# The first layer norm on transposed tokens, its row sums halved on GpSimd, and a later first stack load

**Profiler page.** One profiled execution on the slowest core, in us unless ns is written; L12 is line 12 of the kernel. 1 busy time (PEld: TensorE's weight loads), 2 busy tenths in 40 slices (PEclk: granted clock), 3 DMA queues, 4 the chain that ended last, 5 costly groups with the idle time before them and its releaser, 6 DMA issues.

```text
span 2734.8 us, 48817 instructions
## 1 busy us (share of the span) xinstructions
PE 2517.2 (92%) x14346; PEld 1173.2 (43%) x14346; DVE 1858.3 (68%) x2146; ACT 1648.2 (60%) x3136; POOL 538.2 (20%) x629
## 2 busy tenths in 40 slices
PE   5999999999999999999999999489999999999994
PEld 2333333333333333333333333355555565555552
DVE  6788788788788788788778784145555555555562
ACT  1677777777777777777767777145544455444540
POOL 3211211211211211211211200022221222122220
PEclk7899999999999999999999999689999999999996
DMA  2132232232232232232232230004333342333323
GB/s 50 35 66 57 46 72 56 45 72 56 44 69 56 48 71 55 47 71 55 46 69 52 52 65 23 26 16 103 82 79 105 100 100 77 92 92 108 92 72 105
DMA packets 170802, 179.62 MB, mean 66 GB/s; under 512 B 36617, under 2 KB 137993, under 8 KB 170761
## 3 DMA queue, kind: packets, MB, share of 16 engines
q1 hardware_dynamic: 170760, 179.09, 28.8%
HBM read 67.81 MB, written 50.89 MB: 43 GB/s over the span
## 4 chain that ended last, share of the span: by engine, by line
PE 84%; ACT 6%; DVE 3%; issue 3%; DMA 2%; SPq 0%; POOL 0%; ACTq 0%; DVEq 0%; POOLq 0%
PE banks L1170 23%; PE banks L1182 19%; PE banks L1329 8%; PE banks L1316 6%; ACT probs L788 5%; PE banks L1340 4%; PE banks L1097 2%; PE banks L1283 2%; PE banks L1299 2%; PE banks L1270 2%; PE banks L1094 1%; PE banks L1086 1%; PE banks L1107 1%; PE banks L1121 1%; PE banks L1100 1%
## 5 line engine op out<-in xcount | busy, mean ns | idle before, releaser
L946 DVE TENSOR_REDUCE neg_max<-banks 128x1 f32<-128x1024 f32 x1024 | 1236.1, 1222 | 298.9 <-PE banks L1159 294.7
L788 ACT ACTIVATE probs<-banks 128x512 f32<-128x512 f32 x2048 | 1092.9, 599 | 405.3 <-PE banks L1170 402.2
L1170 PE MATMUL banks<-qs,ks 50*128 50x512 f32 x2048 | 790.9, 458 | 61.4 <-ACT probs L788 60.1
L1159 PE MATMUL banks<-ks,qs 48*128 48x512 f32 x2048 | 797.4, 466 | 14.1 <-DMA ks<-parts 10.4
L1170 PEld LDWEIGHTS banks<-qs,ks 50*128 50x128 f32 x2048 | 330.4, 188 | 744.3 <-ACT probs L788 428.2
L1182 PE MATMUL banks<-probs,v_ones 128*32 128x512 f32 x4096 | 562.3, 622 | 0.0
L1159 PEld LDWEIGHTS banks<-ks,qs 48*128 48x128 f32 x2048 | 334.3, 191 | 31.7 <-DVE neg_max L946 17.2
L1329 PE MATMUL banks<-probs,v_new 128*128 128x512 f32 x512 | 261.2, 609 | 0.0
L1316 PE MATMUL banks<-ks,qs 128*128 128x512 f32 x768 | 249.2, 436 | 2.9 <-DVE ks L1010 1.7
L1040 DVE TENSOR_REDUCE neg_max<-banks 128x1 f32<-128x1024 f32 x128 | 156.6, 1224 | 105.4 <-PE banks L1316 105.3
L627 POOL TENSOR_SCALAR v_ones<-v_new 128x256 f32<-128x256 f32 x64 | 26.4, 413 | 774.0 <-PE banks L1182 674.5
(11 more groups left out here) (175 smaller groups left out, 2521.7 us busy)
## 6 DMA issues: line engine op xcount, KB each, us to landing
qs<-parts SPq DMA_DIRECT2D x384, 64.0 KB, 2.3
ks<-parts SPq DMA_DIRECT2D x384, 64.0 KB, 2.3
up_dram<-centered SPq DMA_DIRECT2D x64, 256.0 KB, 3.2
z_h<-up_dram SPq DMA_DIRECT2D x64, 256.0 KB, 4.4
down_dram<-parts SPq DMA_DIRECT2D x128, 128.0 KB, 2.1
v_ones<-down_dram SPq DMA_DIRECT2D x32, 512.0 KB, 4.8
x_in<-in_x SPq DMA_DIRECT2D x16, 512.0 KB, 3.3
heads_out<-pv SPq DMA_DIRECT2D x256, 32.0 KB
```

Of the source, the lines that this page charges most:

```text
L788: nc.scalar.activation(probs[:, g % RING, q, :], banks[:, ring_bank(i, j), :], ACT.Exp, scale=SCALE0).then_inc(s_exp, 1)
L946: nc.vector.tensor_reduce(neg_max[:, p % 2, j, c:c + 1], banks[:, 2 * j:2 * j + 2, :].rearrange("n a m -> n (a m)"), AX_X, ALU.max, negate ...
L1159: ins = nc.tensor.matmul(banks[:, 2 * (t % 2) + k, :], qs[r:r + KROWS, p, c * P:(c + 1) * P], ks[r:r + KROWS, p, k * HALF:(k + 1) * HALF], ...
L1170: nc.tensor.matmul(bank, ks[r:r + KROWS + 2, p, c * P:(c + 1) * P], qs[r:r + KROWS + 2, p, k * HALF:(k + 1) * HALF], start=True, stop=True ...
```

**Old kernel.**

| what | value |
|---|---|
| median of 3 runs | 2734.71 us |
| the profiled execution | 2736.48 us, span 2734.8 us |
| granted TensorE clock, mean | 0.957 of full speed |
| busy in the span: PE, DVE, ACT, POOL | 92%, 68%, 60%, 20% |
| busy in 200 to 1700 us (first loop): PE, DVE, ACT, POOL | 1443.19, 1187.70, 1104.69, 278.68 us |
| chain that ended last, by engine | PE 84%, ACT 6%, DVE 3% |
| first element: first square on POOL, first q matmul, first score matmul | at 12.82, 28.10, 45.13 us |

**Reference program.**

```python
# layer 0, for each batch element: 1024 tokens of 128 channels
x_flat = x.reshape(B, C, N).transpose(0, 2, 1)
mu, var = mean(x_flat, -1), variance(x_flat, -1)
x_norm = (x_flat - mu) * rsqrt(var + 1e-5) * ln_g + ln_b
q, k, v = heads(x_norm @ qkv_w.T)            # 8 heads of 16
out = softmax(q @ k.T * 16 ** -0.5) @ v
x = merge(out) @ proj_w.T + proj_b + x_flat
# layer 1: whitening of channel groups with a matrix root by 10 Newton-Schulz steps
# layer 2: group norm, one-head attention over 1024 tokens, residual
# layer 3: upsampling filter, leaky ReLU, downsampling filter
```

**Patch.** The next element's x is transposed in 128 x 128 blocks by TensorE (two jobs, `tin`), so that tokens lie on partitions, and ScalarE copies it to SBUF. GpSimd then does the whole normalisation: sums over the 128 channels by seven additions of one half to the other, negative mean, subtraction, squares, sums again, the power, the multiplication. Three jobs (`tout`) transpose back, and ScalarE applies gain and bias as it moves them. VectorE has no part in it any more. `q`, `k`, `v`, `proj`, `mean`, `turn`, `gram` and `fold` stand 2 to 6 steps later, and the load of the first pair's stack of q and k is issued at step 33 in place of 27, that of the second at 39 in place of 37. Declarations of tiles and semaphores are left out of the diff.

```diff
 
 
 JOBS_A = sorted(
-    [(2, "center0", "next"), (4, "center1", "next"), (8, "var", "next"), (12, "rstd0", "next"), (14, "rstd1", "next"),
-     (18, "q0", "next"), (20, "q1", "next"), (22, "k0", "next"), (24, "k1", "next"), (28, "v0", "next"), (30, "v1", "next"),
-     (32, "proj0", "last"), (34, "proj1", "last"), (36, "mean", "last"), (44, "turn0", "last"), (46, "turn1", "last"),
-     (50, "gram", "last"), (54, "fold", "last")]
+    [(2, "tin0", "next"), (4, "tin1", "next"), (18, "tout0", "next"), (20, "tout1", "next"), (22, "tout2", "next"),
+     (24, "q0", "next"), (26, "q1", "next"), (28, "k0", "next"), (30, "k1", "next"), (32, "v0", "next"), (34, "v1", "next"),
+     (36, "proj0", "last"), (38, "proj1", "last"), (40, "mean", "last"), (46, "turn0", "last"), (48, "turn1", "last"),
+     (52, "gram", "last"), (56, "fold", "last")]
     + [(at % STEPS, f"shift{p}", "this" if at >= 0 else "next") for p, at in enumerate(SHIFT_STEPS)])
 
-BY_ACT = ("center", "q", "k", "v", "turn", "shift")
+TOUT = ((0, 3), (3, 6), (6, NCH))
+
+BY_ACT = ("tin", "tout", "q", "k", "v", "turn", "shift")
 
 
 def kind_of(name):
...
                         for b in range(B - 1):
                             load_cov(b)
                     if u == 0 and nxt and this:
-                        sp.wait_ge(s_xn, 2 * (i + 1))
+                        sp.wait_ge(s_xn, i + 1)
                         sp.dma_start(x_in[:, :], x_bcn[i + 1]).then_inc(s_xin, 16)
                     if u == 0 and this:
                         if not (isinstance(i, int) and i == 0):
...
                     for p in range(NPAIR - 1):
                         if u == (NCH * 2) * p + 18 and this:
                             spread_pv(p, i)
-                        if u == (27, 37, 52)[p] and nxt:
+                        if u == (33, 39, 52)[p] and nxt:
                             if this:
                                 wait_alone(sp, s_logit, 2 * STEPS * i + 4 * NCH * (p + 1))
                             load_stack(p, i + 1)
...
                     fill_values(NPAIR - 1, i)
                 if nxt:
                     b = i + 1
-                    for k in range(2):
-                        moved(pool, i, f"center{k}")
-                        pool.sem_inc(s_passed, 1)
-                        nc.gpsimd.tensor_tensor(half(sq, k), half(xm, k), half(xm, k), ALU.mult).then_inc(s_sq, 1)
-                    moved(pool, i, "var")
+
+                    xt, xt_sq = (t[:, :].rearrange("n (k c) -> n k c", c=P) for t in (xm, sq))
+
+                    def by_token(t):
+                        return t[:, :].unsqueeze(2).broadcast_to([P, NCH, P])
+
+                    def row_sums(to, of, done):
+
+                        part, width = of, P // 2
+                        while width > 1:
+                            nc.gpsimd.tensor_tensor(xt_sq[:, :, 0:width], part[:, :, 0:width], part[:, :, width:2 * width], ALU.add)                                .then_inc(s_prep, 1)
+                            part, width, done = xt_sq, width // 2, done + 1
+                            pool.wait_ge(s_prep, PREP * b + done)
+                        nc.gpsimd.tensor_tensor(to[:, :].unsqueeze(2), part[:, :, 0:1], part[:, :, 1:2], ALU.add).then_inc(s_prep, 1)
+
+                    moved(pool, i, "tin1")
+                    pool.sem_inc(s_passed, 1)
+                    row_sums(sum8, xt, 0)
+                    wait_alone(pool, s_prep, PREP * b + 7)
+                    nc.gpsimd.tensor_scalar(sum8[:, :], sum8[:, :], -1.0 / P, 0.0, ALU.mult, ALU.add).then_inc(s_prep, 1)
+                    pool.wait_ge(s_prep, PREP * b + 8)
+                    nc.gpsimd.tensor_tensor(xt, xt, by_token(sum8), ALU.add).then_inc(s_prep, 1)
+                    pool.wait_ge(s_prep, PREP * b + 9)
+                    nc.gpsimd.tensor_tensor(xt_sq, xt, xt, ALU.mult).then_inc(s_prep, 1)
+                    pool.wait_ge(s_prep, PREP * b + 10)
+                    row_sums(var8, xt_sq, 10)
+                    wait_alone(pool, s_prep, PREP * b + 17)
+                    nc.gpsimd.tensor_scalar(var8[:, :], var8[:, :], 1.0 / P, LN_EPS, ALU.mult, ALU.add).then_inc(s_prep, 1)
+                    pool.wait_ge(s_prep, PREP * b + 18)
                     nc.gpsimd.tensor_tensor(rstd8[:, :], var8[:, :], minus_half[:, :], ALU.pow).then_inc(s_prep, 1)
-                    wait_alone(pool, s_prep, PREP * b + 1)
-                    for k in range(NCH):
-                        ins = nc.gpsimd.tensor_scalar(diag[:, k, :], ident[:, :], rstd8[:, k:k + 1], 0.0, ALU.mult, ALU.add)
-                    ins.then_inc(s_diag, 1)
-                    for k in range(2):
-                        moved(pool, i, f"rstd{k}")
-                        pool.sem_inc(s_passed, 1)
-                        nc.gpsimd.tensor_scalar(half(xn, k), half(xm, k), g0[:, 0:1], b0[:, 0:1], ALU.mult, ALU.add).then_inc(s_xn, 1)
+                    pool.wait_ge(s_prep, PREP * b + 19)
+                    nc.gpsimd.tensor_tensor(xt, xt, by_token(rstd8), ALU.mult).then_inc(s_xn, 1)
                 if last:
                     pool.wait_ge(s_inv, 16 * i)
                     for k in range(2):
...
                         moved(pool, i, name)
                         pool.sem_inc(s_passed, 1)
                         nc.gpsimd.tensor_scalar(hi, f, 1.0, 0.0, ALU.mult, ALU.add).then_inc(s_prep, 1)
-                        pool.wait_ge(s_prep, PREP * b + 2 + t)
+                        pool.wait_ge(s_prep, PREP * b + 20 + t)
                         nc.gpsimd.tensor_tensor(lo, f, hi.bitcast(F32), ALU.subtract).then_inc(s_split, 1)
                     moved(pool, i, "v1")
                     pool.sem_inc(s_passed, 1)
...
                 act.wait_ge(s_job, job_no(i, name))
                 kind, k = kind_of(name), int(name[-1])
                 bank = banks[:, ring_bank(i, name), :]
-                if kind == "center":
+                if kind == "tin":
                     ins = nc.scalar.activation(half(xm, k), bank, ACT.Copy)
+                elif kind == "tout":
+                    first, end = TOUT[k]
+                    ins = nc.scalar.activation(xn[:, first * P:end * P], bank[:, 0:(end - first) * P], ACT.Identity, scale=g0[:, 0:1], bias=b0[:, 0:1])
                 elif kind in "qk":
                     if k == 0 and not (isinstance(i, int) and i < 0):
                         act.wait_ge(s_split, 2 * (i + 1))
...
                 k = int(name[-1]) if name[-1] in "01" else 0
                 bank = banks[:, ring_bank(i, name), :]
                 dve.wait_ge(s_job, job_no(i, name))
-                if name == "var":
-                    ins = nc.vector.tensor_scalar(var8[:, :], bank[:, 0:NCH], LN_EPS, None, ALU.add)
-                elif name.startswith("rstd"):
-                    ins = nc.vector.tensor_tensor(half(xm, k), half(xm, k), bank, ALU.mult)
-                elif name.startswith("proj"):
+                if name.startswith("proj"):
                     dve.wait_ge(s_xres, 16 * i)
                     ins = nc.vector.scalar_tensor_tensor(half(x1, k), bank, pb0[:, 0:1], half(x_res, k), ALU.add, ALU.add,
                                                          accum_out=row_sum[:, k:k + 1])
...
 
                 dve.wait_ge(s_load, LOADS)
                 nc.vector.tensor_scalar(qkv_b[:, 0:1], qkv_b[:, 0:1], SCALE2, None, ALU.mult).then_inc(s_const, 1)
+                dve.wait_ge(s_wready, 1)
                 nc.vector.tensor_scalar(w2[:, 0, :], w2[:, 0, :], SCALE2, None, ALU.mult).then_inc(s_const, 1)
                 nc.vector.tensor_tensor(res_bias[:, :], pb2[:, 0:1], pb2[:, 1:2], ALU.add).then_inc(s_const, 1)
                 nc.vector.tensor_tensor(wh_bd[:, :, :], same_group[:, :, :], wh_rep[:, :].unsqueeze(1).broadcast_to([P, NGRP, G]), ALU.mult)\
...
                         maxima(t, i)
                     if t >= STEPS and nxt:
                         maxima(t - STEPS, i + 1)
-                    if u == step_a("rstd1") + 2 and isinstance(i, int) and i == -1:
+                    if u == step_a("tout1") + 2 and isinstance(i, int) and i == -1:
                         later_constants()
                     if u == 9 and last:
                         dve.wait_ge(s_pvout, 8 * 16 * NPAIR * i)
...
                 ins = nc.tensor.transpose(banks[:, t // 4, t % 4 * P:(t % 4 + 1) * P], w_raw[:, t, :], ident[:, :])
             ins.then_inc(s_turn, 1)
             pe.wait_ge(s_wready, 1)
-            pe.wait_ge(s_const, 7)
+            pe.wait_ge(s_const, 5)
 
             def job(i, name):
 
                 kind, k = (name[:-1], int(name[-1])) if name[-1].isdigit() else (name, 0)
                 bank = free_bank(i, name)
-                if kind == "center":
+                if kind == "tin":
                     if k == 0:
                         pe.wait_ge(s_xin, 16 * (i + 2))
-                    ins = nc.tensor.matmul(bank, center[:, :], half(x_in, k), start=True, stop=True)
-                elif kind == "var":
```

(31 more changed lines are left out.)

**Estimate beforehand.** The prediction took TensorE to bound the first loop and summed 2734.7 - 50 (fifteen elements) + 5 (chain overrun) + 5 (later first scores) = 2695 us, with a range of 2672 to 2735.

**After the run.** Faster: a run takes 1.5% less time than it did.

The changed kernel takes 2695.27 us (median of 4 runs, 2694.58 to 2696.68), the kernel before 2737.39 us (4 runs, 2727.95 to 2741.75). The ratio is 0.9848, 95% interval 0.9831 to 0.9865. The four runs of the changed kernel lie within 2.1 us, those of before within 13.8 us.

A forecast was written before the change was run, and what follows sets the result against it.

The forecast's parts named there:

- TensorE is the bound in the loop, and a job there is paid once per element: First loop: TensorE busy 1443 of 1500 us, so a job's cost is paid once per element unless a wait replaces it.
- Removed 6.45 us, added 2.63, a gain of 3.8 per element, 3.3 after small waits: TensorE per element: centering, variance and spreading matmuls out, 16 transposes in; ring waits from ScalarE's bank moves return half a microsecond.
- Fifteen elements gain, 50 us in all: First loop: fifteen elements lie in it, each gaining 3.3 us, 50 us together.
- GpSimd's chain of about 17.5 us fits into 19 by little: GpSimd's normalisation, from second inward move to step 18: about 17.5 us estimated, 19 us free.
- An allowance of 5 us for an overrun: GpSimd's chain in the loop: a 1 us overrun costs 15 us, so 5 us were added on average.
- The first scores start 5 us later: First element: nothing hides GpSimd's chain, which with the way back replaces steps of 15.3 us; about 5 us added.
- The later stack load costs nothing: Delayed stack load: eight steps of 1.6 us remain before it is needed, so no cost.
- The other side: halvings that cost several times their size, and 2795 us: GpSimd's narrow, strided halvings make the chain 26 us, TensorE stands 7 us per element; slower by over 0.5% had chance 0.10.

The follow-up runs named there:

- the two traces with 64 columns: Kernel before with its variance matmuls widened to 64 columns, 2715.49 us; changed kernel with eight 64-column matmuls added at step 10, 2714.59 us.
- the trace with one added column: Changed kernel with eight f32 matmuls of one moving column added ahead of the transpose in the job at step 10: 2738.57 us, ratio 1.0007.

**Why the prediction was right in the time and wrong in its main term.**

The measured outcome is 42 us less, 2737.39 to 2695.27, where 2695 was forecast. It has two causes. The first is the granted clock of TensorE, which no longer falls to half behind matmuls of one moving column, because the job that had them is gone. With the variance matmuls of the kernel before widened from one column to 64, which makes them no shorter, the kernel took 2715.49 us: 22 us less by the medians, 11 to 23 by the interval of the ratio. The second, from there to 2695.27, 20 us, is the new form of the layer norm itself. In the traces, thirteen periods of the loop give 40 us, of which 23 are the clock's and 17 the new form's.

- **TensorE is the bound in the loop, and a job there is paid once per element.** Half right. TensorE's sequence sets the period, but it also waits 0.15 to 0.3 us in two steps without a job for a bank that ScalarE still reads. Two steps last 2.69 us without a job, 3.1 to 3.3 with a job of 0.44 to 0.66 us, 3.38 with one of 1.12. A job's length is paid only above that floor. With all 16 transposes issued twice the kernel took 2699.74 us, 4.5 more, where payment in full would have been some 37.
- **Removed 6.45 us, added 2.63, a gain of 3.8 per element, 3.3 after small waits.** This is the step that failed. The removed lengths were read correctly, and the five new jobs record 2.86 us. But at unchanged clock the period fell only from 101.14 to 99.85, by 1.29 us, not 3.3: five jobs gave way to five others, and the largest part lies in one of them, the variance job, whose two steps lasted 4.24 us. The other 1.78 us (102.92 to 101.14) came from the clock, which the prediction never looked at, though the trace of before showed it: in windows of 5 us the granted clock read 0.50 behind a variance job of 16 one-column records, in eleven of thirteen elements. That both sum to 3.07, close to the 3.3 forecast, is a coincidence.
- **Fifteen elements gain, 50 us in all.** Thirteen periods gained 40.0 us; the first and the last of the fifteen together lost 0.5. The 10 us that are missing here cancel the two additions of 5 us below, neither of which came. That the forecast hit to 0.3 us is luck.
- **GpSimd's chain of about 17.5 us fits into 19 by little.** Right, for the row sums, squares and scalings of the next element that GpSimd does one behind the other. They took 16.4 us, and 18.1 were free. The halvings cost 3.9 us per sum with their waits, close to the forecast, and the subtraction, squares and final product 1.90 to 1.92 each rather than 2.37. With the outward jobs two steps earlier TensorE waited 1.06 us in each element, and the kernel took 2710.87 us.
- **An allowance of 5 us for an overrun.** Not needed: no wait for the chain stands in the loop.
- **The first scores start 5 us later.** They started 6.2 us later (45.13 to 51.29 us), but by ScalarE's first move of attention results the lead was the other way, 108.9 against 108.57. The kernel before ran at clock 0.50 once more from 94 to 101 us, behind its first variance job in the loop; the changed one ran at 1.00 there. So the 5 us added for this did not come either.
- **The later stack load costs nothing.** Right in the loop, and it is needed: with the loads back at steps 27 and 37 the kernel took 2892.34 us. In the first element, however, the row of the fourth pair came late behind the second stack in the DMA queue. TensorE waited 1.5 us at 154.9 us and then ran at half clock until about 165.
- **The other side: halvings that cost several times their size, and 2795 us.** It did not come: the seven halvings took 3.5 us together, where 3.2 was forecast, and the smallest 0.20.

The spread of the runs fits the same cause. Where the loop has falls of the clock their number and length vary, and the runs of before differ by 13.8 us; without them the changed kernel's runs differ by 2.1. That link is argued, not tested. The mean granted clock of each run goes with its time, in 13 further runs of the kernel before from 0.960 in the shortest (2728.61 us) to 0.949 in the longest (2746.28). But the kernel with the widened variance matmuls showed no fall in the loop of its one trace, and its runs still spread over 14.2 us, with 0.971 in the shortest and 0.964 in the longest; where the clock was low in the long ones is not known.

**What to carry to other kernels.**

Before pricing a job on a busy TensorE, look at the granted clock in windows of a few microseconds right behind it: a mean of 0.98 over the loop hid falls to half in eleven of thirteen elements. Here a job of one-column matmuls cost as much again behind itself as within; the same job with 64 columns had the same length and no fall. Where other waits set a floor to the pace, measure a job by the distance of the starts around it, with and without it, and not by its recorded length.

**What the runs showed of the hardware that was not expected.**

- Sixteen matmul records of one moving column, 1.95 us with PE recorded as fully busy, were followed by a granted clock of 0.50 in 11 of 13 and in 9 of 13 elements, in two different kernels and at two places of the loop, and never in the loops of the two traces with 64 columns. What was moved differed too, squares and 1/128 in one, weights and ones in the other, and the outcome did not. A shorter job of one column, four records in 0.61 us, stands in every element of the changed kernel, and no fall followed it.
- A wait of 1.51 us by TensorE at 154.9 us was followed by half clock. A wait of 1.37 us at the same place, in the trace with one added column, was not, waits of 1.06 us in every element never were, and in waits of 9.4 us the clock fell each time.

```profile
156.37 0.50 PE L1184 MATMUL banks<-qs,ks 50*128 50x512 f32 x1 [1.51 <-DMA qs<-shift_t]
```

- GpSimd's two-input operations over 128 x 1024 took 1.90 us with a per-token operand repeated over the channels, 1.92 with one tile as both inputs, and 2.36 with two full tiles in the split of q and k. The Trainium skill, "GPSIMD Engine Reference", section "3.1 Elementwise — side-by-side cycle accounting", gives 4497 ns for an addition of 2048 elements, from which half is an estimate of 2.25 us; the 2.36 lies near it, the 1.90 below.
- The seven halvings of 1024 values per partition, with results of 512 down to 8 values, took 1.27, 0.73, 0.46, 0.32, 0.25, 0.22 and 0.20 us: from 64 values down the cost hardly follows the size.
